# Normalisation and attention in one phase, for the three attentions with heads of 8

### Which function is being tuned?

```python
x = x + jnp.tanh(g_xattn[l]) * xattn_l(_layernorm(x), ctx_1024, ctx_1024, ...)
x = x + jnp.tanh(g_ffn[l]) * ffn_l(_layernorm(x), ...)

def _layernorm(x, axis=-1, eps=1e-05):
    m = jnp.mean(x, axis=axis, keepdims=True)
    v = jnp.var(x, axis=axis, keepdims=True)
    return (x - m) / jnp.sqrt(v + eps)

# layer 3's attention; layer 0 also rotates q and k (rotary) and masks keys after the query
qh = (q @ w_q.T + b_q).reshape(bsz, t, H, D).transpose(0, 2, 1, 3)
kh = ...; vh = ...
attn = jax.nn.softmax(jnp.einsum('bhtd,bhsd->bhts', qh, kh) * scale, axis=-1)
ctx = jnp.einsum('bhts,bhsd->bhtd', attn, vh)
out = ctx.transpose(0, 2, 1, 3).reshape(bsz, t, H * D) @ out_w.T + out_b
```

### Which lines change?

For layers 0, 1 and 3 the normalisation phase and its meeting are gone, and its work stands in the attention phase. TensorE projects the first keys at once. It transposes normalised group 0 ahead of the first query projection, and groups 1 to 7 behind it. VectorE and ScalarE normalise groups 0 to 2 ahead of the first query halves, the rest behind them. VectorE zeroes K[0] in quarters between those groups; GpSimd computes all eight groups' factors, then zeroes K[1]. SyncE orders group 0 as: write keys, stage context, constants of K[0], spread keys, write queries, spread queries. The constants of K[1] come with group 1 and have a semaphore of their own, and the feed-forward's weights are issued after group 1's spreads. The normalised rows have a buffer in W_att in place of work.

```diff
@@ tensor, job_run
+                first = isinstance(g, int) and g == 0
+                if first and job == "qp":
+                    norm_turn(0)
+                    pe.wait_ge(ln_stored, turn0 + 1)
...
+                if first and job == ("qp2" if rotary else "qp"):
+                    for n in range(1, NG4):
+                        norm_turn(n)
...
+                if isinstance(g, int) and g == 1:
+                    pe.wait_ge(ln_stored, turn0 + NG4)
...
-                                pe.wait_ge(s["k_const"], 128)
+                                pe.wait_ge(s["k_const0" if isinstance(g, int) and g == 1 else "k_const1"], 64)
@@ scalar
+            act.wait_ge(w_loaded, w_count)
...
+            def norm_early():
+
+                for n in range(EARLY + 1):
+                    norm_half(n)
+                    if n:
+                        norm_store(n - 1)
+
+            def norm_rest():
+
+                for n in range(EARLY + 1, NG4 + 1):
+                    if n < NG4:
+                        norm_half(n)
+                    norm_store(n - 1)
+                act.wait_ge(scale_ready[l], 2)
...
+                    if first:
+                        norm_early()
                     high_of(job[0], ps[:], g, f"{job}_ready", g + 1)
+                    if first:
+                        norm_rest()
@@ vector
         def vector(dve):
-            dve.wait_ge(load_tables, N_TABLES)
-            set_constants(dve)
+            dve.wait_ge(w_loaded, w_count)
...
+            def norm_early():
+
+                dve.memset(Q[0].rearrange("p c t -> p (c t)"), 0.0)
+                for n in range(EARLY + 1):
+                    norm_half(n)
+                    zero_keys(n)
+
+            def norm_rest():
+
+                norm_half(EARLY + 1)
+                zero_keys(3)
+                norm_half(EARLY + 2)
+                dve.memset(Q[1].rearrange("p c t -> p (c t)"), 0.0).then_inc(s["zeros_dve"], 1)
+                norm_half(EARLY + 3)
+                dve.memset(mcat.rearrange("p b c r -> p (b c r)"), 0.0)
...
+                for n in range(EARLY + 4, NG4):
+                    norm_half(n)
...
+            norm_factors()
+            scales()
+            dve.wait_ge(load_tables, N_TABLES)
             rounds(dve, iteration)
@@ gpsimd
+            pool.wait_ge(ln_dve, base_v + 4)
+            for n in range(NG4):
+                some = slice(4 * n, 4 * n + 4)
+                pool.tensor_tensor(rstd[:, some], t[5][:, some], minus_half[:, some], ALU.pow).then_inc(ln_pow, 1)
+                pool.wait_ge(ln_pow, group0 + n + 1)
+                pool.tensor_tensor(shift[:, some], minus_mean[:, some], rstd[:, some], ALU.mult).then_inc(ln_pool, 1)
             pool.memset(K[1].rearrange("p c j t -> p (c j t)"), 0.0).then_inc(s["zeros_pool"], 1)
             rounds(pool, iteration)
@@ sync
+            write(0, 0)
+            sp.dma_start(cst[0], ctxT[:, 0:T]).then_inc(s["ctx_staged"], 16)
+            sp.wait_ge(s["zeros_dve"], 1)
+            constants(0)
+            spread(0, 0)
+            write(0, 1)
+            spread(0, 1)
+            for g in range(1, NG):
                 wait(sp, s["v_ready"], g - 1)
                 sp.dma_start(cst[g % 2], ctxT[:, g * T:(g + 1) * T]).then_inc(s["ctx_staged"], 16)
...
+                if g == 1:
+                    sp.wait_ge(s["zeros_pool"], 1)
+                    constants(1)
+                    sp.wait_ge(s["zeros_dve"], 2)
+                write(g, 0)
+                write(g, 1)
                 wait(sp, s["st_ready"], 16 * (g - 1))
...
+                spread(g, 0)
+                spread(g, 1)
+                if g == 1:
+                    loads_later(sp)
```

More of the change, by code:

```diff
@@ L805, in body, with narrow_attention @@
     heads_dram = nc.dram_tensor("heads", (2, 2, H, 3, 8, 4 * S), FP16).ap()
-    def narrow_attention(l):
+    def narrow_attention(l, loads_later):
         dh, GB = HEAD_DIMS[l], 4
@@ L821, in narrow_attention @@
             turn2 = W_att.take([T], F32)
+        xn = W_att.take([2, 4, D], F32)
         stacks.restart()
@@ L845, in narrow_attention @@
                  "ones_set", "kp_ready", "qp_ready", "k32_done", "q32_done", "v_ready", "hi_k", "hi_q", "hi_v", "lo_kq",
-                 "lo_v", "zeros_dve", "zeros_pool", "k_const", "k_wrote", "q_wrote", "k_spread", "q_spread", "turn_done"]
+                 "lo_v", "zeros_dve", "zeros_pool", "k_const0", "k_const1", "k_wrote", "q_wrote", "k_spread", "q_spread", "turn_done"]
         s = {n: phase_sem("att", n) for n in names}
         w_loaded, w_count = att_loaded[l], att_loads(l)[1]
+        use = ln_uses["n"]
+        ln_uses["n"] += 1
+        base_v, group0, turn0 = use * (STEPS + NG4), use * NG4, ln_uses.get("turned", 0)
+        ln_uses["turned"] = turn0 + NG4
+        t = [ln_small[:, i, :] for i in range(10)]
+        mean, minus_mean, rstd, shift = t[7], t[8], t[6], t[9]
+        NORM_BANK = 4
+        EARLY = 2
         slots = {(0, 0): ["yt"], (0, 1): ["kp"] + ["kp2"] * rotary, (0, 2): ["yb"], (0, 3): ["qp"] + ["qp2"] * rotary,
@@ L957, in job_run, with norm_turn @@
                     pe.matmul(ps[:], w, src[:, bass.ds(g * T, T)], start=True, stop=True).then_inc(s[f"{job[0]}p_ready"], 1)
+                if first and job == ("qp2" if rotary else "qp"):
+                    for n in range(1, NG4):
+                        norm_turn(n)
+            def norm_turn(n):
+                pe.wait_ge(ln_dve, base_v + STEPS + n + 1)
+                pe.wait_ge(ln_act, group0 + n + 1)
+                wait(pe, ln_stored, turn0 + n - 1)
+                for k in range(4):
+                    last = pe.transpose(PS[NORM_BANK + n % 2][:, 128 * k:128 * k + 128], xn[:, n % 2, k, :], ident[:])
+                last.then_inc(ln_turned, 1)
             def mask(ps, which):
@@ L1043, in scalar, with norm_half, norm_store @@
         def scalar(act):
+            act.wait_ge(w_loaded, w_count)
+            def norm_half(n):
+                act.wait_ge(ln_pool, group0 + n + 1)
+                wait(act, ln_turned, turn0 + n - 1)
+                for k in (2, 3):
+                    b = 4 * n + k
+                    last = act.activation(xn[:, n % 2, k:k + 1, :], X[:, b:b + 1, :], ACT.Identity, scale=rstd[:, b:b + 1],
+                                          bias=shift[:, b:b + 1])
+                last.then_inc(ln_act, 1)
+            def norm_store(n):
+                act.wait_ge(ln_turned, turn0 + n + 1)
+                act.copy(xnT[:, 512 * n:512 * n + 512], PS[NORM_BANK + n % 2][:]).then_inc(ln_stored, 1)
+            def norm_early():
[9 more added lines that the diff above has]
+                act.wait_ge(scale_ready[l], 2)
             def exps(b, quad):
@@ L1072, in job_run @@
                 elif job in ("kp", "qp") and not rotary:
+                    first = isinstance(g, int) and g == 0 and job == "qp"
+                    if first:
+                        norm_early()
                     high_of(job[0], ps[:], g, f"{job}_ready", g + 1)
+                    if first:
+                        norm_rest()
                 elif job == "v":
@@ L1113, in vector, with norm_factors, norm_half, zero_keys @@
-        def vector(dve):
-            dve.wait_ge(load_tables, N_TABLES)
-            set_constants(dve)
+        def vector(dve):
+            dve.wait_ge(w_loaded, w_count)
+            def norm_factors():
+                m0, v0, m1, v1 = (stats[:, :, i] for i in (1, 2, 4, 5))
+                dve.tensor_tensor(t[0], m0, m1, ALU.subtract)
+                dve.tensor_tensor(t[1], m0, m1, ALU.add)
+                dve.tensor_tensor(t[2], v0, v1, ALU.add).then_inc(ln_dve, 1)
+                dve.wait_ge(ln_dve, base_v + 1)
+                dve.tensor_tensor(t[3], t[0], t[0], ALU.mult).then_inc(ln_dve, 1)
+                dve.wait_ge(ln_dve, base_v + 2)
+                dve.scalar_tensor_tensor(t[4], t[3], 32.0, t[2], ALU.mult, ALU.add).then_inc(ln_dve, 1)
+                dve.wait_ge(ln_dve, base_v + 3)
+                dve.tensor_scalar(t[5], t[4], 1.0 / D, LN_EPS, ALU.mult, ALU.add)
+                dve.tensor_scalar(minus_mean, t[1], -0.5, None, ALU.mult).then_inc(ln_dve, 1)
+                dve.tensor_scalar(mean, t[1], 0.5, None, ALU.mult).then_inc(ln_dve, 1)
+                dve.wait_ge(ln_dve, base_v + STEPS)
+            def norm_half(n):
+                dve.wait_ge(ln_pool, group0 + n + 1)
+                wait(dve, ln_turned, turn0 + n - 1)
+                for k in (0, 1):
+                    b = 4 * n + k
+                    last = dve.tensor_scalar(xn[:, n % 2, k:k + 1, :], X[:, b:b + 1, :], mean[:, b:b + 1], rstd[:, b:b + 1],
+                                             ALU.subtract, ALU.mult)
+                last.then_inc(ln_dve, 1)
+            def zero_keys(c):
+                last = dve.memset(K[0][:, c, :, :].rearrange("p j t -> p (j t)"), 0.0)
+                if c == 3:
+                    last.then_inc(s["zeros_dve"], 1)
+            def norm_early():
```

(47 more changed lines are left out.)

### What did one profiled run look like?

How to read it: one execution, slowest core, us unless ns; L and a number is a source line. 1 busy time by engine, 2 the same in 40 slices (tenths; PEclk the granted TensorE clock), 3 DMA queues, 4 the chain that set the end, 5 groups by cost and what they waited for, 6 DMA issues and landing times. The chain is left out here.

```text
span 1786.2 us, 50116 instructions
## 1 busy us (share of the span) xinstructions
PE 1443.7 (81%) x17818; PEld 1009.3 (57%) x17818; DVE 1201.2 (67%) x2780; ACT 1148.9 (64%) x2260; POOL 961.0 (54%) x923
## 2 busy tenths in 40 slices
PE   4689898499994899839968999999977599954886
PEld 2356565255552566624537888888744366643554
DVE  4466665577774777566657999999836577857332
ACT  3267677455553799848766777777743399963443
POOL 3267677234444688824545444444432488974663
PEclk7799998599996999859979999999978699965998
DMA  5312120000002333101000000000002332230110
GB/s 154 84 44 83 43 77 18 7 1 1 1 1 62 90 88 87 37 1 48 1 5 2 3 3 3 3 3 3 3 7 107 90 94 84 69 95 27 45 57 18
DMA packets 75665, 73.58 MB, mean 41 GB/s; under 512 B 10580, under 2 KB 69434, under 8 KB 75204
## 3 DMA queue, kind: packets, MB, share of 16 engines
q1 hardware_dynamic: 72340, 64.50, 12.6%
q0 software_dynamic: 3120, 6.30, 1.2%
HBM read 40.23 MB, written 25.62 MB: 37 GB/s over the span
## 5 line engine op out<-in xcount | busy, mean ns | idle before, releaser
L1212 POOL TENSOR_TENSOR work<-work 128x512 f16<-128x512 f32 x384 | 435.0, 1158 | 152.4 <-ACT work L1050 136.8
L1124 DVE TENSOR_REDUCE work<-bank 128x4 f16<-128x512 f32 x384 | 257.4, 691 | 67.4 <-PE bank L969 65.2
L1049 ACT ACTIVATE work<-bank 128x512 f16<-128x512 f32 x384 | 243.1, 633 | 87.2 <-PE bank L981 80.8
L1050 ACT ACTIVATE work<-bank 128x512 f32<-128x512 f32 x384 | 244.1, 636 | 0.0
L1633 POOL TENSOR_TENSOR work<-work 128x512 f16<-128x512 f32 x112 | 129.6, 1160 | 189.1 <-ACT work L1627 188.0
L784 POOL TENSOR_TENSOR work<-work 128x512 f16<-128x512 f32 x128 | 147.0, 1159 | 147.1 <-ACT work L640 147.0
L1571 PE MATMUL bank<-xnT,stacks 128*128 128x512 f16 x744 | 189.4, 384 | 4.7 <-DVE work L1645 3.9
L969 PE MATMUL bank<-stacks 128*128 128x512 f16 x384 | 149.7, 392 | 31.4 <-DMA stacks<-in_k_rows 21.3
L996 PE MATMUL bank<-stacks,work 128*128 128x9 f16 x1536 | 152.7, 168 | 8.1 <-POOL work L1212 6.3
L981 PE MATMUL bank<-work,stacks 128*128 128x128 f16 x1536 | 150.7, 221 | 1.5 <-ACT work L1050 0.7
L998 PE MATMUL bank<-stacks,work 128*128 128x9 f16 x1536 | 151.5, 167 | 0.0
(11 more groups left out here) (278 smaller groups left out, 3785.0 us busy)
## 6 DMA issues: line engine op xcount, KB each, us to landing
heads<-work SPq DMA_DIRECT2D x144, 128.0 KB, 2.4
stacks<-heads SPq DMA_DIRECT2D x192, 96.0 KB
work<-ctxT SPq DMA_DIRECT2D x24, 256.0 KB, 3.6
X<-in_x SPq DMA_DIRECT2D x4, 512.0 KB, 6.9
stacks<-in_ctx SPq DMA_DIRECT2D x4, 512.0 KB, 6.2
W_ffn<-in_F_up SPq DMA_DIRECT2D x1, 2048.0 KB, 7.5
W_ffn<-in_F_down SPq DMA_DIRECT2D x1, 2048.0 KB, 11.9
rows<-X SPq DMA_DIRECT2D x1, 2048.0 KB, 9.4
```

The lines of the kernel that those rows point to most:

```text
L1049: act.activation(Phi[:, quad, :], ps[:], ACT.Exp, scale=scale)
L1050: act.activation(P32[:, quad, :], ps[:], ACT.Exp, scale=scale).then_inc(s["exp_done"], 1)
L1124: dve.tensor_reduce(dst, PS[quad % 2][:].rearrange("p (h k) -> p h k", h=4), AX, ALU.max).then_inc(s["max_done"], 1)
L1212: pool.tensor_tensor(Plo[:, quad, :], P32[:, quad, :], Phi[:, quad, :], ALU.subtract).then_inc(s["plo_pool"], 1)
```

### How fast was the old version?

| | us |
|---|---|
| time, median of 3 runs (lowest, highest) | 1785.9 (1784.46, 1786.83) |
| the profiled execution: time, span | 1788.03, 1786.2 |
| busy: TensorE, VectorE, ScalarE, GpSimd | 1443.7, 1201.2, 1148.9, 961.0 |
| layer 0: first statistics step, first attention projection, first scores | 21.38, 36.69, 64.49 |
| layer 1: the same | 544.46, 559.76, 581.35 |
| layer 3: the same | 1370.56, 1385.85, 1407.64 |

### What did the forecast say?

No engine is saturated ahead of the first scores of three attentions; a serial chain from statistics to first scores sets the time. Savings of 8 + 11 + 11 = 30 us gave 1757 us, range 1749 to 1767.

### What happened to the run time?

The edit saved 1.4% of the run time.

The changed kernel takes 1760.81 us (median of 4 runs, 1760.16 to 1763.28) against 1786.37 us for the kernel before, timed beside it: a ratio of 0.986, 95% interval 0.9843 to 0.9877, 25.6 us less. The profiled execution took 1763.28 us, its span 1761.4 us.

The account below looks back on a forecast made before the run.

Parts of the forecast that it names:

- That nothing in the steady groups changes, and the earlier start is kept: Attention groups after the first scores: steady groups are unchanged, so the earlier first scores should shorten the whole by as much.
- Layer 1, forecast 11 us: Layer 1's attention: normalisation with its meeting (15.3 us) goes under the chain, scores at about 26 us, 11 us saved.
- Layer 0, forecast 8 us: Layer 0's attention: GpSimd's power steps (10 us) and 6.92 us zeroing precede its key half; scores at 56.7, 8 us earlier.
- Layer 3, forecast 11 us: Layer 3's attention, a copy of layer 1: the same 11 us saved ahead of the first scores.
- the hazard: Feed-forward weight loads behind the second group's spread may hold back third-group transfers, up to 4 MB in layer 3; little loss expected.
- The wait for the second key buffer's constants: Before layer 1's first scores: they waited 10.54 us on these constants, which move behind the spreads.
- The way to the other side: All three attentions: weight loads queue ahead of head transfers, TensorE's clock drops, costing over 30 us: 1792 us; slower given 0.02.

### Why was the prediction right, and where it missed?

**The outcome.** The kernel became 25.6 us faster (1786.37 to 1760.81), inside the forecast range of 1749 to 1767 around 1757. The main cause is that normalisation no longer stands ahead of an attention's own first steps but runs beside them, so that the first scores start sooner: by 6.9 us in layer 0, and by 10.2 and 10.1 us, counted from the first statistics step, in layers 1 and 3. In layer 1 the key buffer K[0], which VectorE used to zero after the normalisation and the meeting, is ready 13.1 us after that step in place of 22.3: 9.2 of the 10.2 us. The queries must be early as well: with all eight groups put back ahead of the first queries, in the new phase and with the new order of transfers, the kernel took 1778.75 us, and 17.9 us of the 25.6 were gone again.

How the gain divides among these parts stays open. In that run the last groups also waited 5.55 us in layers 1 and 3, and 5.74 us in layer 0, for VectorE rows held beside GpSimd's zeroing of K[1], a wait on the way to the queries that the kernel before did not have. Without it layer 1's scores would come, by an estimate from its rows, at 27.5 us (33.1 less 5.55) against 26.7 in the changed kernel, so the seven groups alone may be worth much less than 17.9 us. No run took the meeting away alone, or had all groups ahead without that wait.

**That nothing in the steady groups changes, and the earlier start is kept: held in layers 0 and 1.** In layer 1 the first scores came 10.2 us earlier relative to the first statistics step (26.7 against 36.9 us) and the whole attention was 10.0 us shorter. In layer 3 this step failed, see below.

**Layer 1, forecast 11 us, measured 10.0.** The forecast put the last zero of K[0] at 14 us and the scores at 26, behind the landing of the queries' spread; they came at 13.1 and 26.7. The zeroing came 0.9 us early, but the path ended elsewhere: the scores stood behind TensorE's own transposes and value projection. The sum had no term for VectorE and GpSimd in each other's way. One tensor_scalar of 128x128, 0.34 us in the median, took 7.07 us while GpSimd zeroed K[1] (6.92 us); transposes and the value projection came late behind it. With that zeroing on VectorE no such row was over 1.18 us and the first row maximum came 1.0 us earlier, but the first scores still came at 26.7 us, now behind the spread, and the attention was only 0.45 us shorter. So the wait beside the zeroing explains little of the missing 1.0 us. The Trainium skill, page "SBUF — State Buffer", section "Who interferes with whom", says that a tensor_scalar in a two-port mode and GpSimd need the same port pair and that the later one blocks fully. Layer 0 of the changed kernel agrees: GpSimd's zeroing ran from 34.57 to 41.49 us, and the tensor_scalar rows that began behind it, at 36.02, ended at 41.64. The trace does not say in which mode they ran, and in layer 1 the two rows begin within 0.1 us of each other. VectorE's memset did not block: in the kernel before, GpSimd's zeroing in layer 0 ran from 36.70 to 43.62 us, and beside it VectorE's timeline has

```profile
37.46 0.91 DVE L1105 MEMSET stacks<- 128x1024 uint32 x1 [0.16 <-issue]
...
40.24 3.47 DVE L1106 MEMSET stacks<- 128x4096 uint32 x1 [0.80 <-PE bank L957]
```

and these forms take the same 0.91 and 3.47 us where GpSimd zeroes nothing: 0.91 in all twelve quarters of K[0] in the changed kernel, and 3.47 for K[1] in the kernel that zeroes it on VectorE.

**Layer 0, forecast 8 us, measured 8.5.** That GpSimd's power steps and its zeroing would set the time here was right: with the zeroing moved to VectorE the first scores came at 50.37 us in place of 57.61. That the sum came so close was luck. Two errors were off against each other: the first scores came 0.9 us later than forecast (57.61 against 56.7), and 1.6 us were won later, in the early groups, where the kernel before had a stretch at a granted clock of 0.57 (94 to 98 us) and the changed one has 1.00. The forecast had no term for that.

**Layer 3, forecast 11 us, measured 6.8: this step failed.** The prediction named the hazard, that the feed-forward's weights now follow the second group's transfers, 4 MB of them here, and dismissed it because a group lasts long enough. Its first scores still came 10.1 us earlier; 3.2 us of that were lost in the groups behind them. The head transfers were not what suffered first. TensorE stopped for 1.93 us with no semaphore to wait for while the DMA engines were 99% busy, and then ran at the lower clock level, 0.56 and 0.59 of full speed, for 4 us; the group took 21.6 us where layer 1's took 18.9. With layer 3's weights issued four groups later it took 18.9, the attention 207.8 us in place of 210.6, and the kernel 1759.31 us: 1.5 us less by the medians, about half of the 2.9 us that the two traces show in this layer. The cost also depends on how the loads meet the groups: in the kernel with K[1] zeroed by VectorE, whose first row maximum of layer 3 comes 1.6 us sooner, the same loads cost two groups 5.9 us together (20.1 and 25.4 us against 18.9 and 20.7 in layer 1), with another stop of 1.66 us and then one row of scores waiting 2.58 us for the heads' transfer. That last wait is the one that the prediction had named, and with all groups ahead of the queries layer 3 had it too, 2.61 us.

What TensorE waited for in those 1.93 us is not shown. A packet of the instruction queue lies in the microsecond in which it stopped:

```profile
q1 hardware_dynamic: 409, 0.35, 102.9%
q8 instruction: 1, 0.02, 5.9%
```

These are packets, MB and share of 16 engines from 1406 to 1407 us. The Trainium skill, page "Runtime: NRT & Kernel Launch", section "Instruction fetch mechanics", says that a sequencer fetches its next page of instructions over a DMA queue of its own; a fetch held up behind 4 MB would look like this, but the rows do not name the engine that it was for.

**The wait for the second key buffer's constants.** The prediction named the 10.54 us wait in front of the first scores as one for these constants, which the change moves away, though its sum had no term for it. Nearly all of that wait is for the chain up to the landing of the spread, which stays: with only those constants taken out of the wait, in the kernel before, 9.67 us of it were left in layer 1, and the kernel took 1783.48 us, 2.0 us less. A wait row names what came last, not what would be saved without it.

**The way to the other side**, weights ahead of the heads' transfers and a lower clock costing over 30 us, was the right mechanism at a tenth of the size: 2.9 us in the profiled execution, in one layer, and it was TensorE's stop more than the heads' transfers.

### What carries over to other kernels?

When a phase that prepares data stands before a pipeline that needs only its first piece, let the first piece alone go ahead and price the rest beside the chain; here putting the rest back ahead cost 17.9 us in three places, part of it a wait beside GpSimd's zeroing. Let what the pipeline needs besides that piece, zeroed buffers and first transfers, run beside the phase too. Then look at what the moved work now runs beside: a long GpSimd zeroing next to VectorE's tensor_scalar, and bulk weight loads inside the first groups of a pipeline, each took part of the gain back. Both can be moved: K[1]'s zeroing to VectorE behind its last group gave 5.1 us (7.7 won in layer 0, where GpSimd also has a step of the keys to do, and 2.3 lost in layer 3); layer 3's weights four groups later gave 1.5 us.

### What did the runs show of the hardware that was not expected?

- A VectorE tensor_scalar of 0.34 us (median) lasted 7.07 us beside a GpSimd memset of 6.92 us, while VectorE memsets beside a GpSimd memset of the same length kept their 0.91 and 3.47 us.
- TensorE stood still for 1.93 us, and in another kernel 1.66 us, by no semaphore, while 4 MB of bulk loads were on their way (DMA engines 99% busy); with them elsewhere the same place ran through. The share alone is not enough: in layer 0 it was 0.98 for 4 us and TensorE was busy throughout.
- Starting sooner is not always kept: with the first row maximum 0.9 us earlier in layer 1 of the kernel before, only the second constants taken out of the wait, TensorE was granted 0.50 for 3 us (587 to 590 us) where the same work had had 1.00 before, and the attention took the same 217.4 us.
